# Gate product of a state-space layer on ScalarE and GpSimd, other rows for empty expert slots, query evictions and total reads reordered

**Profile.** How to read it: one execution, slowest core, us unless ns; L and a number is a source line. 1 busy time by engine, 2 the same in 40 slices (tenths; PEclk the granted TensorE clock), 3 DMA queues, 4 the chain that set the end, 5 groups by cost and what they waited for, 6 DMA issues and landing times. The chain is left out here.

```text
span 2354.6 us, 38521 instructions
## 1 busy us (share of the span) xinstructions
PE 1869.9 (79%) x11288; PEld 1295.9 (55%) x11289; DVE 1559.4 (66%) x3387; ACT 1033.4 (44%) x2950; POOL 1244.2 (53%) x1000
## 2 busy tenths in 40 slices
PE   6799968888887667999879999699538999998100
PEld 6488833343433243677548777588414888876100
DVE  7799739999999968333547777377687333332733
ACT  1667546756565323333247777333206333332000
POOL 2687517777667610788425555366001555543776
PEclk9799979999999977999989999899765999999555
DMA  9121031403021052899601110000502999998343
GB/s 293 30 103 43 5 118 60 144 1 124 20 90 54 0 157 68 222 295 251 147 14 33 33 33 24 30 2 2 192 0 75 289 282 288 281 260 232 107 116 102
DMA packets 163806, 272.06 MB, mean 116 GB/s; under 512 B 28722, under 2 KB 97300, under 8 KB 162708
## 3 DMA queue, kind: packets, MB, share of 16 engines
q1 hardware_dynamic: 130708, 199.72, 25.8%
q0 software_dynamic: 30464, 68.19, 12.4%
q10 hardware_dynamic: 2496, 2.44, 0.3%
HBM read 218.74 MB, written 51.53 MB: 115 GB/s over the span
## 5 line engine op out<-in xcount | busy, mean ns | idle before, releaser
L997 POOL TENSOR_TENSOR b_h<-b_h,b_bcb 128x1024 f32<-128x1024 f32 x128 | 301.9, 2358 | 151.3 <-DVE b_h L1054 150.7
L1566 POOL DMA_INDIRECT m1x_xb<-scratch_xn,m_tok x192 | 183.0, 953 | 327.0 <-DVE m1x_yb L1763 170.4
L822 PE MATMUL b_psy<-b_h,ident 128*128 128x512 f32 x512 | 252.8, 621 | 69.5 <-POOL b_h L997 69.3
L1054 DVE TENSOR_TENSOR_SCAN b_h<-b_dA,b_pbx 128x1024 f32<-128x1024 f32 x128 | 292.6, 2286 | 4.4
L1613 PE MATMUL m1x_psh<-m1x_xe,m1x_w 128*128 128x128 f32 x1536 | 209.5, 280 | 19.0 <-DMA m1x_w<-in_m_w 18.2
L822 PEld LDWEIGHTS b_psy<-b_h,ident 128*128 128x128 f32 x512 | 93.6, 194 | 210.3 <-POOL b_h L997 123.3
L953 ACT ACTIVATE b_dA<-b_delta,b_A 128x504 f32<-128x504 f32 x256 | 166.8, 706 | 93.3 <-DVE b_h L1054 87.8
L1750 DVE TENSOR_TENSOR m1x_hT<-m1x_sg,m1x_psh 128x128 f32<-128x128 f32 x192 | 55.3, 288 | 229.5 <-ACT m1x_sg L1700 229.5
L1613 PEld LDWEIGHTS m1x_psh<-m1x_xe,m1x_w 128*128 128x128 f32 x1536 | 189.1, 194 | 28.6 <-issue 18.0
L1936 POOL TENSOR_TENSOR x_s<-x_s,x_rs 128x1024 f32<-128x1024 f32 x64 | 121.2, 1893 | 126.8 <-DVE x_rs L2102 126.8
L1048 DVE TENSOR_TENSOR b_pbx<-b_pdx,b_bcb 128x1024 f32<-128x1024 f32 x128 | 157.6, 1231 | 20.9 <-ACT b_pdx L936 14.8
(11 more groups left out here) (452 smaller groups left out, 4409.9 us busy)
## 6 DMA issues: line engine op xcount, KB each, us to landing
m1x_w<-in_m_w SPq DMA_DIRECT2D x192, 256.0 KB, 4.2
b_bcb<-scratch_bc_rows SPq DMA_DIRECT2D x64, 512.0 KB, 4.7
scratch_y<-m1x_yb SPq DMA_DIRECT2D x192, 128.0 KB
m_w<-in_m_w SPq DMA_DIRECT2D x64, 368.0 KB, 4.5
a_c<-in_ctxT SPq DMA_DIRECT2D x16, 512.0 KB, 4.6
m_w<-in_m_w SPq DMA_DIRECT2D x64, 128.0 KB, 4.6
x_area<-in_ctxT SPq DMA_DIRECT2D x32, 256.0 KB
m_w2all<-in_m_w SPq DMA_DIRECT2D x1, 8192.0 KB, 25.1
```

Source lines behind the costliest of these rows:

```text
L822: mm = pe.matmul(psy[:, k % 2, :], ident[:, :], h[:, u % HB, j, :], start=False, stop=(nq == NQ - 1 and j == CQ - 1))
L997: q.tensor_tensor(hs, hs, bcb[:, 1, CQ * nq:CQ * nq + CQ], ALU.mult).then_inc(sem("hc"), 1)
L1054: v.tensor_tensor_scan(h[:, u % HB].rearrange("p j n -> p (j n)"), dA[:, u % DB].rearrange("p j n -> p (j n)"), pbx[:, :, :].rearrange("p ...
L1566: g.indirect_dma_start(out=xb[:, j, :], out_offset=None, in_=xn, in_offset=bass.IndirectOffsetOnAxis(ap=tok[:, b:b + 1], axis=0)).then_inc ...
```

**Timings so far.**

| | before |
|---|---|
| time, median of 3 | 2363.03 us (2361.62 to 2366.58) |
| span of the profiled execution | 2354.6 us |
| TensorE matmul busy | 1869.9 us (79%) |
| VectorE busy | 1559.4 us (66%) |
| ScalarE busy | 1033.4 us (44%) |
| GpSimd busy | 1244.2 us (53%) |
| ScalarE's waits for the query products (L1723 for L1678) | 17.2 us, 8 waits |
| state-space units, about | 380 to 840 us |
| layer 0's expert blocks, about | 950 to 1133 us |
| layer 1's expert blocks, about | 1810 to 2180 us |

**Task.**

```python
deltaA = jnp.exp(delta[..., None] * A)
BX = delta[..., None] * Bm[:, :, None, :] * xc[..., None]
_, hs = jax.lax.associative_scan(combine, (deltaA, BX), axis=1)
y = jnp.einsum('bldn,bln->bld', hs, Cm) + Dp * xc
out = y * jax.nn.silu(z) @ W_out.T
```

```python
# layer 0
xb = jnp.zeros((E, CAP, D), xf.dtype).at[se, pos].set(xf[tok], mode='drop')
h = jax.nn.silu(jnp.einsum('ecd,eid->eci', xb, w1)) * jnp.einsum('ecd,eid->eci', xb, w3)
yb = jnp.einsum('eci,edi->ecd', h, w2)
y = jnp.zeros_like(xf).at[tok].add(contrib * wf[:, None])
# layer 1
g = jax.lax.ragged_dot(x_sorted, we_gate, group_sizes)
u = jax.lax.ragged_dot(x_sorted, we_up, group_sizes)
o = jax.lax.ragged_dot(jax.nn.silu(g) * u, we_down, group_sizes)
y = jnp.zeros_like(x_flat).at[tok].add(o * w_sorted[:, None])
```

**Change tried.**

- In the state-space stage a chunk's sums are copied from PSUM to `yz` by ScalarE, ahead of the decays of unit 5 of the next chunk, and multiplied by `z` in place by GpSimd, ahead of its unit 3 of the next chunk. The last chunk's product stays on VectorE. TensorE may write the PSUM bank again after the copy.
- In both expert stages an empty slot of partition p gathers token p instead of token 0. Layer 1 no longer makes `dest`, which only layer 0 uses.
- At the end of layer 0's experts ScalarE's two evictions of a group's queries come after the first and second turned tile of the next group, instead of both ahead of its first.
- The totals are read total by total, as each is complete, for three groups, and added as each arrives.

```diff
-        YZ, LAST = 2, 5
+        YS, YZ, LAST = 5, 3, 5
...
                     if nq == 0 and k >= 2:
-                        pe.wait_ge(sem("yz"), k - 1)
+                        pe.wait_ge(sem("sums_out"), k - 1)
...
+                def chunk_sums(k):
+                    g, c = k // NCH, k % NCH
+                    a.wait_ge(sem("h_free"), NQ * (k + 1))
+                    if g and c == 0:
+                        reader_takes(a, "O", g - 1, 3)
+                    a.activation(yz[:, c, :], psy[:, k % 2, :], ACT.Copy).then_inc(sem("sums_out"), 1)
...
                     for i in range(NU):
+                        if i % NQ == YS and NCH * g + i // NQ:
+                            chunk_sums(NCH * g + i // NQ - 1)
                         for n, q, r in due(ACT_AT, g, i):
...
+                def gated(k):
+                    g, c = k // NCH, k % NCH
+                    q.wait_ge(sem("sums_out"), k + 1)
+                    q.wait_ge(sem("gate"), g + 1)
+                    q.tensor_tensor(yz[:, c, :], yz[:, c, :], z[:, c, :], ALU.mult).then_inc(sem("yz"), 1)
...
                     for i in range(NU):
+                        if i % NQ == YZ and NCH * g + i // NQ:
+                            gated(NCH * g + i // NQ - 1)
                         for n, w, c in due(POOL_AT, g, i):
...
-                        if i % NQ == YZ and NCH * g + i // NQ:
-                            gated(NCH * g + i // NQ - 1)
                         for n, q, t in due(DVE_AT, g, i):
                             added(q, t)
                         scanned(g, i)
...
-                    step(v.tensor_scalar(tok[:, :], table, -1.0, 0.0, ALU.add, ALU.max))
-                    step(v.tensor_scalar(slotv[:, 0, :], table, 0.0, nodest[:, 0:1], ALU.is_equal, ALU.mult))
-                    step(v.scalar_tensor_tensor(dest[:, :], slotv[:, 0, :], -1.0, table, ALU.add, ALU.add))
+                    step(v.tensor_scalar(slotv[:, 0, :], table, 0.0, notok[:, 0:1], ALU.is_equal, ALU.mult))
+                    step(v.scalar_tensor_tensor(tok[:, :], slotv[:, 0, :], -1.0, table, ALU.add, ALU.add))
+                    if capped:
+                        step(v.tensor_scalar(slotv[:, 1, :], table, 0.0, nodest[:, 0:1], ALU.is_equal, ALU.mult))
+                        step(v.scalar_tensor_tensor(dest[:, :], slotv[:, 1, :], -1.0, table, ALU.add, ALU.add))
...
                         for s in range(NSUM):
                             sp.wait_ge(xs("y_added", s), 16 * len(range(s, NB_, NSUM)))
-                        for g in range(NG):
-                            if g >= RB:
-                                sp.wait_ge(xs("summed"), NSUM * (g - RB + 1))
+                            for g in range(RB):
+                                total(g, s)
+                        for g in range(RB, NG):
                             for s in range(NSUM):
...
+                                sp.wait_ge(xs("summed"), NSUM * (g - RB) + s + 1)
+                                total(g, s)
...
                             ln2.scalar_group(a, g)
-                            if g:
-                                queries(g - 1)
...
                                 turned(t)
+                                if g and t % 4 < cross.F2:
+                                    queries(g - 1, t % 4)
+                        for f in range(cross.F2):
+                            queries(NG - 1, f)
...
-                        v.wait_ge(xs("yg", g % RB), 16 * NSUM * (g // RB + 1))
                         for s in range(NSUM):
+                            v.wait_ge(xs(f"yg{s}", g % RB), 16 * (g // RB + 1))
                             v.tensor_tensor(xg, xg, yg[:, g % RB, s, :, :], ALU.add).then_inc(xs("summed"), 1)
```

More of the change, by code:

```diff
@@ L826, in last_output @@
                 def last_output(c):
-                    pe.wait_ge(sem("yz"), NCH * (NG - 1) + c + 1)
+                    if c == NCH - 1:
+                        pe.wait_ge(sem("yz_last"), 1)
+                    else:
+                        pe.wait_ge(sem("yz"), NCH * (NG - 1) + c + 1)
                     if c == 0:
@@ L1055, in scanned, with last_gated @@
                                          pbx[:, :, :].rearrange("p j n -> p (j n)"), 0.0, ALU.mult, ALU.add).then_inc(sem("scan"), 1)
-                def gated(k):
-                    g, c = k // NCH, k % NCH
+                def last_gated():
+                    k, c = NCH * NG - 1, NCH - 1
                     v.wait_ge(sem("h_free"), NQ * (k + 1))
[L1061 to L1064, removed]
+                    v.wait_ge(sem("gate"), NG)
+                    v.tensor_tensor(yz[:, c, :], z[:, c, :], psy[:, k % 2, :], ALU.mult).then_inc(sem("yz_last"), 1)
                 def added(g, t):
@@ L1078, in _ @@
                     v.bn_stats(e["stats"][:, t, :], X[:, t, :]).then_inc(sem("next_bn"), 1)
-                gated(NCH * NG - 1)
+                last_gated()
                 for t in range(4):
@@ L1162, in stage_moe @@
             tokf = r.sb("tokf", [P, NT])
-            nodest = r.sb("nodest", [P, 1])
+            nodest, notok = r.sb("nodest", [P, 1]), r.sb("notok", [P, 1])
             NA = NB_
@@ L1412, in _ @@
                     v.tensor_scalar(nodest[:, :], iotab[:, 0:1], float(T + 1), None, ALU.add)
+                    v.tensor_scalar(notok[:, :], iotab[:, 0:1], 1.0, None, ALU.add)
                     step(v.tensor_copy(tokf[:, :], tokid[:, :]))
@@ L1543, in _, with total @@
                         cross.load(sp, d)
+                        def total(g, s):
+                            sp.dma_start(yg[:, g % RB, s, :, :], totals[s].rearrange("(t p) d -> p t d", p=P)[:, 4 * g:4 * g + 4, :]).then_inc(xs(f"yg{s}", g % RB), 16)
                         for s in range(NSUM):
                             sp.wait_ge(xs("y_added", s), 16 * len(range(s, NB_, NSUM)))
-                        for g in range(NG):
-                            if g >= RB:
-                                sp.wait_ge(xs("summed"), NSUM * (g - RB + 1))
+                            for g in range(RB):
+                                total(g, s)
+                        for g in range(RB, NG):
                             for s in range(NSUM):
-                                sp.dma_start(yg[:, g % RB, s, :, :], totals[s].rearrange("(t p) d -> p t d", p=P)[:, 4 * g:4 * g + 4, :]).then_inc(xs("yg", g % RB), 16)
+                                sp.wait_ge(xs("summed"), NSUM * (g - RB) + s + 1)
+                                total(g, s)
                         sp.wait_ge(cs("weights"), cross.W_ALL)
@@ L1718, in turned, with queries @@
                         a.activation(xnT[:, :, P * t:P * t + P], flat[t % 2][:, 0:D].rearrange("p (k n) -> p k n", k=KD), ACT.Copy).then_inc(cs("xnT"), 1)
[L1720 to L1723, removed]
+                    def queries(g, f):
+                        a.wait_ge(cs("q_done", f), g + 1)
+                        a.activation(cross.qT[:, f, GT * g:GT * g + GT], pgu[f][:, :], ACT.Identity, bias=cross.bq[:, f:f + 1]).then_inc(cs("q_out", f), 1)
                     if capped:
@@ L1741, in _ @@
                                 turned(t)
-                        queries(NG - 1)
+                                if g and t % 4 < cross.F2:
+                                    queries(g - 1, t % 4)
+                        for f in range(cross.F2):
+                            queries(NG - 1, f)
                 @block.vector
```

**Predicted.** Three places, each bound by something else, with VectorE setting the state-space stage's pace and TensorE the first expert blocks': 2363 - 20 (state-space) - 11 (second experts) - 4 (first experts and hand-over) = 2328 us, range 2315 to 2345 us.

**Outcome.** The edit saved 1.6% of the run time.

The changed kernel takes 2325.68 us (median of 4, 2322.49 to 2330.69) against 2364.81 us before (median of 4, 2361.62 to 2369.43). The ratio is 0.9837, 95% interval 0.9821 to 0.9853, or 35 to 42 us less.

The account below looks back on a forecast made before the run.

Parts of the forecast that it names:

- State-space stage, VectorE sets its pace: State-space stage, 380 to 840 us: VectorE sets the pace; moving 15 of 16 gate products off it gains 20 us.
- its two terms: State-space stage: 15 products of 0.67 us, 10 us, plus most of the 14.3 us VectorE stood idle before them.
- The new work hides on ScalarE and GpSimd: State-space stage: GpSimd's products, about 1.2 us each, 18 us in all, fit its 141.7 us of scan waits; ScalarE's copies hide.
- the way to a slower kernel: State-space stage: late decays and GpSimd make 15 hand-overs cost 2 us more each; no gather gain, about 2375 us; slower: chance 0.03.
- Second expert stage: Its last 80 us: empty slots all gather token 0; with spread rows most of 14 us come back, 11 us.
- the price of one address: Second expert stage's end: gathers cost 5.9 against 3.9 us of all engines per MB because empty slots gather one row.
- First expert stage unmoved: First expert stage: blocks run at TensorE's pace, so the gather change gives nothing there.
- Hand-over: After the first expert stage: hiding some of ScalarE's 17.2 us of query-product waits, plus the totals, gains together 4 us.
- Single reads of the totals: Hand-over after the first expert stage: the changed totals gain about 1 us.

**Why the prediction was right, and where its steps were not.**

The time fell from 2364.8 to 2325.7 us; 2328 us had been predicted, by 20 us from the state-space stage, 11 from the second expert stage and 4 from the hand-over between layer 0's experts and the cross-attention. The profiles give 18.4, 15.5 and 1.7 us. The main cause is twofold. With the state-space part alone the kernel took 2344.75 us, 17.3 us less than the 2362.03 us measured beside it: VectorE, which sets the pace there, no longer stood in front of the gate products. With other rows for the empty slots alone it took 2347.19 us, 14.8 us less: the last blocks' gathers no longer all read one row. Together these are 32.1 us of the 39.1 by medians. Each difference is uncertain by some 4 us, and the rest is not explained further. That the total came within 3 us of the forecast is in part luck, since one stage was forecast too small and the other two too large.

*State-space stage, VectorE sets its pace, predicted 20 us: held, but its two terms were mis-sized.* I had 10 us for the fifteen products and about 10 for the idle time in front of them. Where nothing waited, the distance from a scan's start to the next input product was 2.78 us with a gate product between them and 2.32 us without. So a product cost 0.46 us of the engine's time and not the 0.67 us of its record, and fifteen cost 6.9 us. The waits were worth more: with the product left on VectorE and only put three units later, the time from first to last scan fell by 14.9 us (482.1 to 467.2), and the kernel took 2349.60 us, 12.4 us less. Taking the product off as well brought 3.5 us more (463.7): about the 6.9 us less 2.7 us of new idle time in front of the additions to X and 0.7 us in front of the input products. So four fifths of this gain need only another position of the product, and one fifth the other engines. Of a like overlap the Trainium skill says, in "VectorE: DVE Perf Modes", section "The DRAIN you can't avoid", that an operation that is not held starts before the pipeline of the one before has emptied; the trace agrees as far as records show it, with 2.21 us from the scan's start to the product's under a scan recorded at 2.29 us.

*The new work hides on ScalarE and GpSimd: held.* GpSimd's products took 1.27 us each, 19.0 us, and its waits for scans fell from 141.7 to 107.0 us. ScalarE stood 17.5 us for TensorE's output products, and the scans still waited only 4.2 us in 121. With that the way to a slower kernel, about 2375 us by late decays and a late GpSimd, did not come about. (Its sum was not written out: fifteen times 2 us on top of 2363 give 2393, and 2375 comes out only if the 14 us of waits and the 4 us of the hand-over are still taken off.)

*Second expert stage, predicted 11 us because empty slots all gather one row: right in kind, too small, and the mechanism was misread.* I had sized it by a surplus of 14 us in the last 80 us and took a part of it. All of it came back, and a little of the stretch before: the stage fell from 363.7 to 348.2 us. I had called the surplus "the price of one address", and took this into the tests as many reads of one row within a gather. It isn't that. The measure is the time of all 16 DMA engines that the gathers' queue takes per MB: 5.9 us at the end of the kernel before, 3.1 in the changed one. With all empty slots of a block on one row, but each block on its own, the stage took 349.2 us and the gathers 3.47 us per MB, near to spread rows (349.3 us and 3.49 with this part alone). With one row for all blocks, but token 1024 in place of token 0, it took 364.5 us and 6.40 us per MB, as bad as before. What costs is one row that the gathers of successive blocks all read, and it showed only toward the end, where whole blocks are empty: in the 250 us ahead of that, where only part of a block's slots is empty, the kernel before paid 3.26 us per MB with token 0. TensorE felt it through the weights: the median load landed after 6.9 us at the end of the kernel before and after 4.3 in the changed one, and TensorE's products and weight fetches waited for them 12.6 and 8.0 us in the last 110 us before, 2.1 and 0.6 us in the last 94 after. The Trainium skill has it in "DMA: Bandwidth & Descriptors", section "Issuing engines are not separate DMA queues", that DMAs from different engines share 16 DMA engines and interleave; the traces agree, since dearer gathers from GpSimd's queue delayed loads from SyncE's.

What stays open is why: whether the row must be read by two gathers under way at once, or merely often in a row, and in which part of the memory path the reads queue. No run here parts these. How many blocks, or how many slots of a block, must share a row was not tried, nor any shared row but these two.

*First expert stage unmoved: held*, 171.8 us before and 171.9 after.

*Hand-over, predicted 4 us: too large.* The stretch from the last turned block of layer 0's experts to the cross-attention's first product shortened by 1.7 us between the two profiles. With ScalarE's query evictions alone moved it took 77.1 us in one profile, 1.3 us less than the 78.4 us mean of six profiles that evict as before (78.0 to 79.0); all of the change took 77.3 us. The 17.2 us in which ScalarE had waited for query products were not free time: once these waits were gone (4.8 us left), it waited for turned tiles instead (9.0 us, from 1.4) and for the norm's bias (3.9 us, from 0.5). Single reads of the totals, predicted at 1 us, gave nothing that shows.

**What to carry to other kernels.**

Before work is taken off a full engine, look at what stands in front of it: an instruction whose inputs come late can cost more by its place in the queue than by its length, and moving it a few units later may give most of the gain for a one-line edit. Price an instruction by the distance between its neighbours' starts with and without it, not by its own record. Padding slots must read something, and one fixed row for all of them was not harmless where block after block gathered it beside loads that set the pace. Here a row that changed from block to block was enough.

**What the runs showed of the hardware.**

- At the end of the second expert stage, gathers of 128 rows of 1 KB cost 3.1 to 3.5 us of all 16 engines per MB when the row of the empty slots changed from block to block, or within the block, and 5.9 to 6.4 us when it was the same for all blocks, for token 0 and token 1024 alike. One row for all 128 reads of one gather was as cheap as 128 rows. Ahead of the end, where blocks are partly filled, one row for all empty slots cost no more than that (3.26 us with token 0).
- A VectorE product of 128x512 with one operand in PSUM, recorded at 0.66 us, lengthened the chain of scans and input products by 0.46 us in each of fifteen places where nothing waited.
- The start of the kernel varies by about 5 us between executions and goes with TensorE's granted clock: its mean from 62 to 95 us, between the two levels of 1.2 and 2.4 GHz, was 0.71 before and 0.55 after, and the first scan started at 347.8 and 353.3 us. Two single profiles can thus differ by 5 us for no change at all.
